# v's last two taps on ScalarE through one buffer, its 1x1 convolution as three products of halves, and a later statistics chain in a fused attention and convolution kernel

### What does this kernel compute?

```python
# x: (8, 96, 256, 256) float32, one image per core
def _gn(v, G=32, eps=1e-5): ...            # group norm, no affine part
def layer0(x, qkv_w, qkv_dw_w, proj_w):    # channel attention, 6 heads
    qkv = conv1x1(x, qkv_w)
    qkv = depthwise3x3(qkv, qkv_dw_w)
    q, k, v = split(qkv, 3)                # (heads, 16, H*W) each
    q, k = q / norm(q), k / norm(k)        # norms over all pixels
    attn = softmax(q @ k.T * 16 ** -0.5)   # 16 x 16 per head
    return conv1x1(attn @ v, proj_w)
def layer1(x, ...):                        # depthwise 3x3, weights from pooled x
    h = sigmoid(bn(mean(x) @ w1.T))
    return depthwise3x3(x, (h @ w2.T + b2).reshape(C, 3, 3)) + bias
x = x + layer0(_gn(x))
x = x + layer1(_gn(x))
```

### What does the change do?

Tap 7 of v moves from VectorE to ScalarE; it is made in the buffer of tap 8, once that is stored, and is added in DRAM. The 1x1 convolution of v splits x and the weights into a part rounded to f32r (ScalarE) and a rest (VectorE), and adds three products. The statistics start at block 8 with a wider step, so that the fold of the norm moves from block 94 to 111 and v's first product from block 105 to 122. The 13 coefficient products start ahead of the first block, in two banks, and VectorE keeps them instead of ScalarE; 24 warming products go. The ring of turned rows has 4 places for 6. In the last stage small statistics products follow each half of a unit, and the first channel of a chunk waits for the bottom row of the unit alone.

```diff
-RAW_RING = 6
+RAW_RING = 4
-WARM = 6
-STATS_STEP = 2.6
-EARLY = 94
-V_FIRST = 105
-COEF_STEP = 4
+STATS_FROM = 8
+STATS_STEP = 3.15
+EARLY = 111
+V_FIRST = 122
+COEFS_FIRST = 9
-FUSED = 7
+FUSED = 6
+V_HIGH = 2
 def coefs_after(block):
-    return [block // COEF_STEP] if ...
+    return [COEFS_FIRST + block] if COEFS_FIRST + block < NL else []
...
 # GpSimd
-            def v_store(u):
-                if u < LATE:
-                    pool.wait_ge(v_last_made, u + 1)
-                    pool.dma_start(rows, v_last_tap[:, :]).then_inc(v_last_stored, 16)
-                    pool.wait_ge(v_tap, taps_done(u + 1))
-                    pool.wait_ge(v_last_stored, (u + 1) * 16)
-                    pool.dma_start(rows, v_sum[u % 2][:, :], accum_op=ALU.add).then_inc(v_stored[u % 2], 16)
...
+            def last_tap_store(u):
+                pool.wait_ge(v_last_made, u + 1)
+                pool.dma_start(rows_of(u), v_last_tap[:, :]).then_inc(v_last_stored, 16)
+            def late_tap_store(u):
+                pool.wait_ge(v_late_made, u + 1)
+                pool.wait_ge(v_last_stored, (u + 1) * 16)
+                pool.dma_start(rows_of(u), v_last_tap[:, :], accum_op=ALU.add).then_inc(v_late_tap_stored, 16)
+            def v_store(u):
+                pool.wait_ge(v_tap, taps_done(u + 1))
+                if u < LATE:
+                    pool.wait_ge(v_late_tap_stored, (u + 1) * 16)
+                    pool.dma_start(rows_of(u), v_sum[u % 2][:, :], accum_op=ALU.add).then_inc(v_stored[u % 2], 16)
...
-            for u in range(2, NU):
-                v_load(u)
-                v_store(u - 2)
+            for u in range(LATE):
+                if u + 2 < NU:
+                    v_load(u + 2)
+                last_tap_store(u)
+                if u >= 1:
+                    v_store(u - 1)
+                late_tap_store(u)
 # TensorE
             def v_pair(n):
+                pe.wait_ge(v_low, n + 1)
...
-                nc.tensor.matmul(bank(V_BANK)[0:C, :], w_fold[0:C, QK:3 * C], xv[u % 2][:, p * 512:(p + 1) * 512],
-                                 start=True, stop=True).then_inc(v_made, 1)
+                high, low = x_high[:, n % V_HIGH, :], x_low[:, n % V_HIGH, :]
+                nc.tensor.matmul(bank(V_BANK)[0:C, :], w_high[:, :], high, start=True, stop=False)
+                nc.tensor.matmul(bank(V_BANK)[0:C, :], w_high[:, :], low, start=False, stop=False)
+                nc.tensor.matmul(bank(V_BANK)[0:C, :], w_low[:, :], high, start=False, stop=True).then_inc(v_made, 1)
-            for row in range(HALO + 2):
-                pe.wait_ge(xm_written, row + 1)
-                for _ in range(WARM):
-                    nc.tensor.matmul(small[:, 0:LAGN], xm[:, 0, 0:128], xm[:, 0, 0:LAGN], start=True, stop=True)
+            for d in range(COEFS_FIRST):
+                lag_coefs(d)
...
                 if c == 0:
-                    pe.wait_ge(mixed_taken, halves_done("unit", (k + 1) * CU))
+                    if k + 1 < CHUNKS:
+                        pe.wait_ge(mixed_taken, halves_done("unit", (k + 1) * CU - 1))
+                        pe.wait_ge(bottom_taken, (k + 1) * 2)
+                    else:
+                        pe.wait_ge(mixed_taken, halves_done("unit", NU))
 # VectorE
+            def low_v(n):
+                u, p = n // UP, n % UP
+                dve.wait_ge(v_high, n + 1)
+                if n >= V_HIGH:
+                    dve.wait_ge(v_made, n - V_HIGH + 1)
+                nc.vector.tensor_tensor(x_low[:, n % V_HIGH, :], xv[u % 2][:, p * 512:(p + 1) * 512],
+                                        x_high[:, n % V_HIGH, :].bitcast(f32), ALU.subtract).then_inc(v_low, 1)
...
+                for n in pairs_after(blk - 1):
+                    if n + V_HIGH < NU * UP:
+                        low_v(n + V_HIGH)
 # ScalarE
+            def late_tap(u):
+                eng.wait_ge(v_last_stored, (u + 1) * 16)
+                nc.scalar.activation(v_last_tap[:, :].rearrange("c (j n) -> c j n", j=UB), pairs_of(vb[u % 2], 1, 1),
+                                     ACT.Identity, scale=v_dw[:, TAPS - 2:TAPS - 1]).then_inc(v_late_made, 1)
+            def high_v(n):
...
+                copy(x_high[:, n % V_HIGH, :], xv[u % 2][:, p * 512:(p + 1) * 512]).then_inc(v_high, 1)
             def v_keep(n):
...
+                if n + V_HIGH < NU * UP:
+                    high_v(n + V_HIGH)
+                if p == 1 and u >= 1:
+                    late_tap(u - 1)
                 if p == UP - 1:
                     v_begin(u)
             def v_begin(u):
...
                 if u < LATE:
                     if u >= 1:
-                        eng.wait_ge(v_last_stored, u * 16)
+                        eng.wait_ge(v_late_tap_stored, u * 16)
```

More of the change, by code:

```diff
@@ L132, in coefs_after @@
 def coefs_after(block):
-    return [block // COEF_STEP] if block % COEF_STEP == COEF_STEP - 1 and block // COEF_STEP < NL else []
+    return [COEFS_FIRST + block] if COEFS_FIRST + block < NL else []
 def stats_after(block):
-    return [i for i in range(NU) if int(i * STATS_STEP) == block]
+    return [i for i in range(NU) if STATS_FROM + int(i * STATS_STEP) == block]
 def pairs_after(block):
@@ L222, in edge_rows_out @@
     return first, (q + 1) * CU * U - 2 + 2 * (q == CHUNKS - 1)
-PE_STATS = {0: "v_quad", 2: "x1_squares", 3: "means1", 5: "hidden", 6: "dynamic", 7: "turned", 8: "spread"}
-DVE_STATS = {0: "v_quad", 2: "x1_squares", 3: "scale", 6: "dynamic", 7: "turned", 8: "spread"}
-ACT_STATS = {3: "std1", 5: "gate"}
+PE_STATS = {(0, 1): "v_quad", (1, 1): "x1_squares", (2, 1): "means1", (4, 1): "hidden", (5, 1): "dynamic",
+            (6, 1): "turned", (7, 0): "spread"}
+DVE_STATS = {(0, 1): "v_quad", (1, 1): "x1_squares", (2, 1): "scale", (5, 1): "dynamic", (6, 1): "turned",
+             (7, 0): "spread", (7, 1): "bands"}
+ACT_STATS = {2: "std1", 4: "gate"}
 TAP_LAGS = [(LAGS.index((dx, dy)), (1 - dy) * 3 + 1 - dx) for dx, dy in ((0, 0), (0, 1), (1, -1), (1, 0), (1, 1))]
@@ L307 @@
              + ["spread0", "spread1", "spread2"])
-ACT_STEPS = (["std0", "folded_v"] + ["acc0", "acc2", "acc4"] + [f"ring{j}" for j in range(RING_EARLY)]
+ACT_STEPS = (["std0", "folded_v", "w_high"] + ["acc0", "acc2", "acc4"] + [f"ring{j}" for j in range(RING_EARLY)]
              + ["lags1"] + ["lag_w0", "lag_w2", "lag_w4", "lag_w6"]
@@ L407, in build @@
         raw = sb("x_turned_raw", [128, RAW_RING, LINE], stack=turned_stage)
+        x_high = sb("x_high", [C, V_HIGH, 512], f32r, turned_stage)
+        x_low = sb("x_low", [C, V_HIGH, 512], f32r, turned_stage)
+        w_high, w_low = [sb(f"w_v_{n}", [C, C], f32r, turned_stage) for n in ("high", "low")]
         v_last_tap = sb("v_last_tap", [C, U * W], stack=turned_stage)
@@ L469, in build, with coef_bank @@
         T_BANK, V_BANK = 6, 7
+        def coef_bank(d):
+            return (T_BANK, V_BANK)[d % 2]
         ident_loaded = sem("ident_loaded")
@@ L484, in build @@
         xv_loaded = [sem(f"xv_loaded_{n}") for n in "ab"]
+        v_late_made, v_late_tap_stored = sem("v_late_made"), sem("v_late_tap_stored")
+        v_high, v_low = sem("v_high"), sem("v_low")
         v_made, v_kept, v_halo, v_begun, v_tap = (sem("v_made"), sem("v_kept"), sem("v_halo"), sem("v_begun"),
@@ L504, in build @@
         ye_begun, ye_tap, ye_stored = sem("ye_begun"), sem("ye_tap"), sem("ye_stored")
-        SETUP_DMAS = 9
+        SETUP_DMAS = 8
         ZEROS = 8
@@ L562, in _ @@
                              (b_2[:, :], b2), (b_out[:, :], bias), (v_dw[:, :], dw_v),
-                             (bn_in[:, :], bn), (taps[:, :], dw_t)):
+                             (bn_in[:, :], bn)):
                 sp.dma_start(dst, src).then_inc(setup_loaded, 16)
@@ L648, in _ @@
             stats_done(pool)
[L650 to L653, removed]
             def v_load(u):
@@ L660, in v_load, with rows_of @@
                                    xv_loaded[u % 2], 16)
-            def v_store(u):
-                rows = v_dram[:, u * UB:(u + 1) * UB, :].rearrange("c j n -> c (j n)")
-                if u < LATE:
-                    pool.wait_ge(v_last_made, u + 1)
-                    pool.dma_start(rows, v_last_tap[:, :]).then_inc(v_last_stored, 16)
-                    pool.wait_ge(v_tap, taps_done(u + 1))
-                    pool.wait_ge(v_last_stored, (u + 1) * 16)
-                    pool.dma_start(rows, v_sum[u % 2][:, :], accum_op=ALU.add).then_inc(v_stored[u % 2], 16)
-                else:
-                    pool.wait_ge(v_tap, taps_done(u + 1))
-                    pool.dma_start(rows, v_sum[u % 2][:, :]).then_inc(v_late_stored, 16)
             v_load(0)
             v_load(1)
+            pool.wait_ge(coef_stored, 16)
+            for rows in vb:
+                nc.gpsimd.memset(rows[:, :, 0:WB:WB - 1, :], 0.0).then_inc(v_zeros, 1)
+            nc.gpsimd.memset(vb[0][:, 0, 1:1 + W, :], 0.0).then_inc(v_zeros, 1)
+            def rows_of(u):
```

(74 more changed lines are left out.)

17 lines of the change are left out of this document (6 added, 11 removed).

### What does the profiler show before the change?

One profiled execution on the slowest core, in us unless ns is written; L12 is line 12 of the kernel. 1 busy time (PEld: TensorE's weight loads), 2 busy tenths in 40 slices (PEclk: granted clock), 3 DMA queues, 4 the chain that ended last, 5 costly groups with the idle time before them and its releaser, 6 DMA issues.

```text
span 1219.6 us, 16086 instructions; the slowest of 8 cores (1214.8 to 1219.6 us)
## 1 busy us (share of the span) xinstructions
PE 1178.7 (97%) x6412; PEld 985.2 (81%) x6412; DVE 973.2 (80%) x1126; ACT 590.8 (48%) x1008; POOL 134.2 (11%) x245
## 2 busy tenths in 40 slices
PE   7999959999999999999999999999999999999998
PEld 5878847777777777777777777777789999999998
DVE  1566673898899898998998999987875687777887
ACT  4422233647466666574656655744121343433355
POOL 2010102001010101010101010100200111111100
PEclk9989989999999999999999999999999999999999
DMA  9999982566566756665757565635948988888524
GB/s 239 245 228 260 246 209 68 142 162 158 153 149 181 171 160 163 167 163 148 168 163 170 160 163 154 132 101 111 287 143 239 267 249 243 254 258 256 189 115 165
DMA packets 44170, 225.57 MB, mean 185 GB/s; under 512 B 6940, under 2 KB 8197, under 8 KB 28054
## 3 DMA queue, kind: packets, MB, share of 16 engines
q0 software_dynamic: 20704, 119.95, 39.4%
q1 hardware_dynamic: 23148, 101.54, 28.7%
q10 hardware_dynamic: 244, 3.06, 0.8%
HBM read 147.10 MB, written 77.41 MB: 184 GB/s over the span
## 4 chain that ended last, share of the span: by engine, by line
PE 76%; DMA 11%; DVE 7%; ACT 4%; issue 1%; SPq 0%; POOL 0%; ACTq 0%; DVEq 0%
PE banks L767 38%; PE banks L1028 15%; DMA v_sum_a<-in_x 10%; PE banks L969 9%; PE banks L783 8%; DVE lags L1155 2%; DVE v_sum_b L1089 1%; DVE v_sum_a L1089 1%; PE banks L842 1%; DMA x_turned_raw<-in_x_tiles 1%; ACT x_turned L1398 1%; ACT v_last_tap L1463 1%; DVE x_turned L1075 1%; PE banks L890 1%; ACT x_moving L1398 1%
## 5 line engine op out<-in xcount | busy, mean ns | idle before, releaser
L767 PE MATMUL banks<-x_moving,x_turned 128*128 128x480 f32 x3072 | 757.8, 402 | 1.0 <-ACT x_moving L1398 1.0
L767 PEld LDWEIGHTS banks<-x_moving,x_turned 128*128 128x128 f32 x3072 | 581.1, 190 | 157.6 <-issue 65.3
L1089 DVE SCALAR_TENSOR_TENSOR v_sum_a<-v_rows_a,v_dw,v_sum_a 96x1024 f32<-96x1024 f32 (+2 forms) x168 | 272.9, 1647 | 32.9 <-ACT v_sum_a L1459 29.9
L1089 DVE SCALAR_TENSOR_TENSOR v_sum_b<-v_rows_b,v_dw,v_sum_b 96x1024 f32<-96x1024 f32 (+1 forms) x161 | 271.5, 1710 | 24.7 <-ACT v_sum_b L1459 21.9
L1584 ACT ACTIVATE y<-banks,bias_all 128x128 f32<-128x128 f32 x384 | 109.3, 367 | 162.0 <-PE banks L1028 162.0
L1327 DVE TENSOR_TENSOR bands<-constants,spread 128x264 f32<-128x264 f32 x384 | 143.3, 428 | 2.5 <-PE banks L1028 1.4
L783 PE MATMUL banks<-v_x,w_fold 96*96 96x512 f32 x256 | 131.5, 594 | 3.4 <-ACT v_rows_a L1437 2.7
L969 PE MATMUL banks<-out_w,v_in 97*128 97x128 f32 x1016 | 119.2, 275 | 0.6 <-DVE x_even L1285 0.6
L969 PEld LDWEIGHTS banks<-out_w,v_in 97*128 97x128 f32 x1016 | 116.1, 192 | 0.7 <-issue 0.7
L1437 ACT ACTIVATE v_rows_b<-banks,v_bias 96x512 f32<-96x512 f32 x64 | 46.9, 732 | 135.0 <-PE banks L783 135.0
L1398 ACT ACTIVATE x_turned<-x_turned 128x256 fp32r<-128x256 f32 (+1 forms) x128 | 73.2, 621 | 75.1 <-DVE x_turned L1075 75.0
(11 more groups left out here) (229 smaller groups left out, 658.8 us busy)
## 6 DMA issues: line engine op xcount, KB each, us to landing
x_turned_raw<-in_x_tiles SPq DMA_DIRECT2D x64, 576.0 KB, 6.7
v_x<-in_x POOLq DMA_DIRECT2D x48, 768.0 KB, 11.7
v_in<-v SPq DMA_DIRECT2D x32, 768.0 KB, 7.4
v<-v_last_tap POOLq DMA_DIRECT2D x31, 768.0 KB, 9.7
x_in<-in_x_blocks SPq DMA_DIRECT2D x24, 768.0 KB, 10.1
out<-y POOLq DMA_DIRECT2D x72, 256.0 KB, 6.7
v<-v_sum_a POOLq DMA_DIRECT2D x16, 768.0 KB, 8.0
v<-v_sum_b POOLq DMA_DIRECT2D x16, 768.0 KB, 8.1
```

The lines of the kernel that those rows point to most:

```text
L767: ins = nc.tensor.matmul(bank(k)[:, 0:LAGN], xt[:, slot, start:start + 128], xm[:, first:first + 5, p * C:(p + 1) * C], start=(r == 0 and ...
L1089: return nc.vector.scalar_tensor_tensor(made, rows, v_dw[:, t:t + 1], made, ALU.mult, ALU.add)
```

### What were the times without the change?

| | before |
|---|---|
| time, median of 3 runs | 1224.36 us (1223.04 to 1226.52) |
| profiled execution: time / span | 1221.39 us / 1219.6 us |
| spans of the 8 cores | 1214.8 to 1219.6 us |
| TensorE busy | 1178.7 us (97%) |
| VectorE busy | 973.2 us (80%) |
| ScalarE busy | 590.8 us (48%) |
| 300 to 500 us: TensorE, VectorE, ScalarE busy | 200.0, 186.6, 124.1 us of 200 |
| 920 to 1220 us: TensorE, VectorE, ScalarE busy | 290.1, 222.8, 118.5 us of 300 |
| products of v on TensorE (L783) | first at 197 us, last at 841 us |
| TensorE's longest wait before 300 us | 12.6 us, once, at L799, for the statistics |
| TensorE's waits for the coefficients (L750) | 3.2 us for ScalarE's copy, 1.4 us for a load |
| VectorE's subtraction 128x1152 (L1075) | 1.35 us |

### What was expected?

The prediction took ScalarE's loop through one buffer, not TensorE, to bound v's stage at 20.4 us a turn. Its sum was 1224 + 1 (stage) - 5 (v's start) - 5 (last stage), near 1214 us, range 1189 to 1240.

### What happened to the run time?

The edit cost 0.65% of the run time.

| | before | after |
|---|---|---|
| median of 18 runs | 1224.56 us | 1238.28 us (1227.11 to 1319.54) |
| ratio after / before | | 1.0065 (95% interval 1.0034 to 1.0095) |
| profiled execution: time / span | 1221.39 / 1219.6 us | 1227.83 / 1226.0 us |
| first and last product of v, core 4 | 196.1, 839.6 us | 204.5, 835.2 us |
| span of core 4 | 1218.5 us | 1213.4 us |

The change made the kernel slower by 0.65%, where 1214 us and a gain were forecast. The medians lie further apart than the ratio, because the ratio leaves out the executions in which a die was disturbed: 10 of 18 after the change and, by its times, 1 of 18 before.

The account below looks back on a forecast made before the run.

Parts of the forecast that it names:

- The loop through one buffer sets the stage: v's convolution stage: ScalarE's two taps alternate in one buffer, 20 to 21 us a turn, making 645 us against 644.
- The rival that was named for a slower end: v's stage: landings stay at 9.7 and 8.1 us, turn 21.5 us or more, about 1245 us; any slower end 0.24.
- Three products take 19 us off TensorE: v's 1x1 convolution: three products of halves take 0.70 us for 0.85, about 19 us less over 128 products.
- v starts 5 us sooner: Before v's stage: a 12.6 us wait ends, nine coefficients hide under row loads (15 us), 17 more blocks cost 22 us.
- The last stage gives 5 us: Last stage, after v's products: earlier statistics and a looser wait save about 5 us.
- VectorE does not change, ScalarE fits: v's stage, per unit: VectorE stays at about 19.2 us, ScalarE rises to about 17.7 us and still fits.

### Why was the prediction wrong?

**What the time is made of.** The change was forecast to gain 10 us, to 1214 us (its terms add up to 1215); it lost 0.65%. The main cause of the measured outcome is TensorE's granted clock. In the first measurement pairs of neighbouring cores had stretches of some 160 us at 0.81 of the clock, and the slowest core is what is timed: in all 18 executions it belonged to a pair with a mean clock under 0.976, and 41 of the 72 pairs were such (17 of 32 in the executions that the ratio is made of). What a stretch costs is seen best with tap 7 left out, where nothing else differed: v's products took 621.5 us on the two cores that had one and 607.2 us on the other six. In the changed kernel the two took 643.3 and 641.7 us, the others 624.3 to 636.2. A core whose mean clock is 0.976 or more, called clean below, ends at 1214.5 us in the changed kernel (median of 62 such spans, from 1205 to 1224), 4 us ahead of the 1218.8 us of such cores in the kernel before. Timed again on two chips, with 7 of 40 and 6 of 48 such pairs (4 of 32 and 1 of 36 where the ratio is made of them), the same kernel ran at 0.9975 and 0.9971 of the time before. The forecast had no term for the granted clock at all: that is the step that failed, and it turned a small gain into a loss.

Why the first measurement met more of these stretches is not settled. Of the kernel before only the times are kept from it, so whether it had them there too is not known; beside the repeats it had them in 8 of 76 and 6 of 92 pairs. With one product for three they were about as frequent as in the changed kernel on the same chip (4 of 48 against 6 of 48), and with tap 7 left out, which takes away the stops for the shared buffer, they still came (7 of 20 pairs). Each of the three stretches that a profile holds began 5 to 11 us after both cores of the pair had stopped, if only for 1.4 us, and restarted within 0.3 us of each other; joint stops mostly had no stretch behind them.

**Two other terms missed, and nearly cancelled, which is luck.** By the medians over the eight cores of the two profiled executions v's first product came 11 us later (204.6 for 193.7 us) where 5 us sooner were forecast, its stage was 12 us shorter (631.3 for 643.6) where 1 us longer was forecast, and the rest was 1 us shorter where 5 were forecast: 2 us of gain for 9. A miss of 16 us and one of 13 us the other way nearly cancel.

**"The loop through one buffer sets the stage" was right, and it is where the gain went.** Taps 7 and 8 share a buffer, and each waits for the other's store. With a second buffer (and one place fewer in the ring of turned rows) the kernel took 1194.27 us, and its clean cores ended at 1191.2 us, 24 us sooner than with one. The forecast put a turn of the loop at 20 to 21 us, from 7.5 to 8.5 us for the first store and 8.1 for the adding one. On a clean core the plain store landed in 5.2 us and the adding one in 8.7 us (medians; 5.5 and 8.8 on average), and a turn took 20.0 us: twice 2.0 us for a tap, the two landings, 0.7 us from taps to issues, and 0.9 us in which ScalarE was still at other work when the store had landed. No tap began more than 2.3 us after its landing, so this loop paced the stage; a unit took 19.9 us (631 us over 127 products) and with two buffers 19.1. The term was over-sized by 0.5 us per unit, and the stage by 14 us (645 forecast, 631 measured). The rival that was named for a slower end, landings that stay at 9.7 and 8.1 us with a turn of 21.5 us or more, did not happen; the kernel was slower without it.

The loop reaches TensorE through ScalarE: it waits for a store, and the copy for which TensorE waits stands behind it in program order. TensorE's stops in the stage were 26.6 us on core 4 and 8.5 us with two buffers, up to 5 us at a time on core 1. After such a stop TensorE also ran at the lower clock level for a few us: the first product took 0.71 us for 0.40. The Trainium skill, TensorE: Matmul & The Clock Gate, Part 1: The HAM clock gate, gives 1.2 GHz as the level of an idle array; the trace agrees, with a granted clock of 0.50 of 2.4 GHz after the stop.

**"Three products take 19 us off TensorE" was nearly right in size, and hidden.** With two buffers, going back to one product cost 16 us (1207.3 for 1191.2 us on clean cores); with one buffer it cost 1 us, and 3 us on another chip. A gain on one engine appeared only when the other limit was gone.

**"v starts 5 us sooner" failed.** It started 8 us later on core 4 (204.5 for 196.1 us) and 11 us later by the median of the cores. The wait of 13 us for the statistics did go. But nine coefficients ahead of the first block are not in the shadow of the loads: the first waits 7.5 us for its own load, all nine run at the half rate, 1.6 us each for some 1.05, and the first block waits until they are through, at 25.0 us for 13.9. Then the first four blocks run at the half rate too. The forecast took the coefficients' time from rows made at full clock, and overlooked that this rate had come behind the warming products, which went. With the old start, on top of two buffers, clean cores ended 4.7 us sooner; yet in two of four executions one core ended at 1214 or 1215 us, one of them after it had stayed at 0.50 for 60 us more, so warming products did not bring the clock every time.

**"The last stage gives 5 us" failed in size.** From the last product of v to the end it is 378 us after and 379 us before.

**"VectorE does not change, ScalarE fits" was right.** Busy over 300 to 500 us on core 4 with two buffers: TensorE 196.4, VectorE 193.5, ScalarE 167.3 us. At 19.1 us per unit that is 18.5 us of VectorE, where 19.2 were forecast, and 16.0 us of ScalarE, where 17.7 were.

### What carries over to other kernels?

When an engine is given a second job in a buffer that is emptied by a store, count the turn of that buffer against the unit with what comes on top of the medians: the medians gave 18.6 us, the turn took 20.0 us with the spread of the landings and the engine's other work, and in a unit that needs 19.1 us without it that hid 24 us. Ask what happens to the copies behind the wait in program order. With eight cores compare spans and granted clocks core by core before explaining a difference of a per cent: the clean cores tell what the edit did, the slowest one what was timed. Products that only seem to fill time at the start may help to bring the clock.

### What did the runs show of the hardware?

- The granted clock has a level of 0.81 beside 1.00 and 0.50. In three profiled executions (the changed kernel twice, the kernel with tap 7 left out) it came to one pair of neighbouring cores (0 and 1, or 2 and 3) for 160 to 162 us at once, while the other pair of the die did not fall to it. How often pairs had a mean clock under 0.976 differed far more between the first measurement of the changed kernel (41 of 72 pairs) and its two repeats (7 of 40, 6 of 48) than between the kernels timed beside each other.
- The clock column can read 1.00 at the start of a trace while the products run at half rate: 2.70 us for six 128x480 products at 25 us, about 1.3 us later on. On core 2 of the kernel with the old start it did read 0.50, from 20 to 80 us. At the start, read the durations.
- A store's landing depends on what is in its queue: a plain store of 768 KB that was issued some 6 us behind a load landed in 5.2 us (median of 27), and in the kernel before, a few us behind the sum's store and a load, in 9.7 us. The adding store of the same size took 8.7 us.
